# A transformer layer's projection stage: four weight buffers fed from two queues, and the rounding split otherwise between ScalarE and VectorE

## The chip, the cores and the metric

The kernel runs on all 8 cores of one Trainium2 chip. Each core computes one of the 8 batch items with the same program, and the cores exchange nothing. The time of a run is that of its slowest core, in microseconds (us) on the device. The engines of a core are named as in the profile: PE (TensorE, matmuls), PEld (its weight loads), DVE (VectorE), ACT (ScalarE), POOL (GpSimd) and SP (SyncE). DMAs can be issued from ACT, POOL and SP.

## The reference

For one batch item of 2048 tokens with 1024 channels, the reference computes a layer with two parallel branches on the same normalised input:

```
xn  = layernorm(x)
out = x + attention(xn; wq, wk, wv, wo, 16 heads of 64) + ffn(xn; w1, conv, w2)

act_quant(a)    = clip(round(a * s), -128, 127) / s,   s = 127 / max|a| of the row
weight_quant(w) = clip(round(w * s), -1, 1) / s,       s = 1 / mean|w| of the matrix
ffn(a) = silu(conv3(act_quant(a) @ weight_quant(w1).T) + conv_b), quantised, @ weight_quant(w2).T
```

w1 is 4096 x 1024 and w2 is 1024 x 4096. The scale of `weight_quant` is a mean over the whole matrix, so the weights of the feed-forward branch are read once to form the mean and a second time to be rounded to -1, 0 or 1.

## The kernel before

The program is a sequence of stages. Each stage gives every engine its own list of instructions, and the lists are tied together by semaphores; a name such as `wqv` below is a semaphore, and its value is a count of finished instructions (or 16 for each DMA that has landed). An engine runs its list strictly in order, so an instruction that waits holds up all that stand behind it on that engine. The same holds for DMAs: each is issued by one engine, at its place in that engine's list.

**Stage 1** (`p1_*`) normalises and quantises x in 16 tiles of 128 tokens, and transposes the tiles into `xnT` and `xqT`. Beside it ACT reads w1 and w2 for the first time, in 64 chunks of 128 x 1024 f32 (32 of w1, 32 of w2), and sums their absolute values. The chunks go into the three slots of the buffer `wf`. For each x tile ACT also computes the sum of squares (L215), whose full-size output goes into `sqtrash` and is read by nobody.

**Stage 2** (`p2_*` with `wq_scalar` and `wq_store`) is where the change lies. Two streams of work are woven together.

- The projections q and k. They consist of 16 blocks, numbered r (8 column blocks of wq, then 8 of wk). POOL loads the weights of block r into one of the two slots of `wblk` (`p2_gload`, L445; f32 in memory, cast to bf16 on the way). A block has four groups, n = 4r to 4r+3, of eight matmuls (L471), one group for each 512 tokens. Each group ends in one of three slots of `psA`, and DVE evacuates it into `qT` or `kT` (L520).
- The second pass over w1 and w2, again in 64 chunks `ch`. ACT issues the load of a chunk into one of three slots of `wf` (`qdma`, L383), and scales it, adding the large constant `meff` (L391), which rounds to an integer. DVE subtracts the constant and takes the maximum with -1 (L505), then the minimum with 1 and writes bf16 into one of two slots of `wqb` (L509); the two together are `wclip(ch)`. SP stores that slot to memory, in `w1q_stage` or `w2q_stage` (L413).

DVE's list joins the two streams: evacuation of group n, then `wclip(n)`, then the next evacuation. POOL may load block r once the evacuations of block r-2 are done:

```
if r >= 2:
    g.wait_ge(sem("p2ev"), 4 * (r - 1))
```

and ACT loads chunk ch+2 once `wclip(ch)` is done:

```
s.wait_ge(sem("wqv"), 2 * (ch - 1))      # in qdma(ch)
```

Then the projection v follows: four loads of `wvq` by POOL (L451), each used by 16 groups of eight matmuls of half the width (L487) and one for the bias (L492), evacuated by DVE (L530).

**Stage 3** (`p3_*`) is attention: scores (L593, L596), exponentials on ACT (L618), context (L563, L567). Its first matmul waits for all of stage 2, the stores of the rounded weights among them. **Stage 3.5** (`p35_*`) is the output projection, and **stage 4** (`p4_*`) the feed-forward branch with the rounded weights. In stage 4, ACT already does in two instructions what the quantiser needs, adding `meff` (L745) and then `meffneg` (L750).

Of the kernel before, what the change touches and what calls it, by code (L numbers as in the profile page):

```python
# [33 lines left out]
def _build():  # L34
# [24 lines left out]
    def sem(name):  # L59
        if name not in semn:  # L60
            semn[name] = E(nc.semaphore(name))
            cnt[name] = 0
        return semn[name]
# [34 lines left out]
    def w1_src(ch):  # L98
        r, h = ch // 4, ch % 4
        return w1_d[r * 128:(r + 1) * 128, h * 1024:(h + 1) * 1024]  # L100

    def w2_src(ch):
        return w2_d[ch * 128:(ch + 1) * 128, :]
# [41 lines left out]
    g_xnT = nc.sbuf_tensor("xnT", [128, NCH * 2048], BF16)  # L145
    xnT = g_xnT.__enter__()
    xnTv = xnT.ap().rearrange("p (c t) -> p c t", c=NCH)
    g_sqtrash = nc.sbuf_tensor("sqtrash", [128, 1024], F32)
    sqtrash = g_sqtrash.__enter__()
    g_wf = nc.sbuf_tensor("wf", [128, 3 * 1024], F32)  # L150
    wf = g_wf.__enter__()
    g_x_t = nc.sbuf_tensor("x_t", [128, 2 * 1024], F32); x_t = g_x_t.__enter__()
    g_xn_t = nc.sbuf_tensor("xn_t", [128, 2 * 1024], F32); xn_t = g_xn_t.__enter__()
# [36 lines left out]
    def p1_scalar(s):  # L190
        NW = W1CH + W2CH

        def wdma(ch):
            if ch >= 2:
                s.wait_ge(sem("wabs"), ch - 1)
            src = w1_src(ch) if ch < W1CH else w2_src(ch - W1CH)
            s.dma_start(out=wf[:, (ch % 3) * 1024:(ch % 3 + 1) * 1024],
                        in_=src).then_inc(sem(f"wl{ch % 3}"), 16)
            inc(f"wl{ch % 3}", 16)

        def wabs(ch):
            acc = wsum1[:, ch:ch + 1] if ch < W1CH else wsum2[:, ch - W1CH:ch - W1CH + 1]
            s.wait_ge(sem(f"wl{ch % 3}"), 16 * (ch // 3 + 1))
            s.activation(out=wf[:, (ch % 3) * 1024:(ch % 3 + 1) * 1024],  # L204
                         in_=wf[:, (ch % 3) * 1024:(ch % 3 + 1) * 1024],
                         func=AF.Abs, accum_out=acc).then_inc(sem("wabs"), 1)
            inc("wabs")

        wdma(0); wdma(1)
        for i in range(NT):  # L210
            b = i % 2
            s.wait_ge(sem(f"xl{b}"), 16 * (i // 2 + 1))
            if i >= 1:
                s.wait_ge(sem("p1sq"), i)
            s.activation(out=sqtrash[:], in_=x_t[:, b * 1024:(b + 1) * 1024],  # L215
                         func=AF.Square,
                         accum_out=stt[:, b * 16 + 0:b * 16 + 1]).then_inc(sem("p1sq"), 1)
            inc("p1sq")
            for ch in (4 * i, 4 * i + 1):
                wabs(ch)  # L220
                if ch + 2 < NW:
                    wdma(ch + 2)
            s.wait_ge(sem("p1v"), 18 * i + 5)
            s.activation(out=stt[:, b * 16 + 3:b * 16 + 4],
                         in_=stt[:, b * 16 + 2:b * 16 + 3],
                         func=AF.Sqrt).then_inc(sem("p1sqrt"), 1)
            inc("p1sqrt")
            for ch in (4 * i + 2, 4 * i + 3):
                wabs(ch)
                if ch + 2 < NW:  # L230
                    wdma(ch + 2)
# [139 lines left out]
    g_wqb = nc.sbuf_tensor("wqb", [128, 2 * 1024], BF16)  # L371
    wqb = g_wqb.__enter__()

    def wq_scalar(s):
        NW = W1CH + W2CH
        s.wait_ge(sem("wmv"), WSC)
        wlbase = [cnt[f"wl{j}"] for j in range(3)]

        def qdma(ch):
            if ch >= 2:  # L380
                s.wait_ge(sem("wqv"), 2 * (ch - 1))
            src = w1_src(ch) if ch < W1CH else w2_src(ch - W1CH)
            s.dma_start(out=wf[:, (ch % 3) * 1024:(ch % 3 + 1) * 1024],  # L383
                        in_=src).then_inc(sem(f"wl{ch % 3}"), 16)
            inc(f"wl{ch % 3}", 16)

        qdma(0); qdma(1)
        for ch in range(NW):
            scl = sw1c if ch < W1CH else sw2c
            s.wait_ge(sem(f"wl{ch % 3}"), wlbase[ch % 3] + 16 * (ch // 3 + 1))  # L390
            s.activation(out=wf[:, (ch % 3) * 1024:(ch % 3 + 1) * 1024],  # L391
                         in_=wf[:, (ch % 3) * 1024:(ch % 3 + 1) * 1024],
                         func=AF.Identity,
                         bias=meff[:, 0:1], scale=scl[:, 0:1]).then_inc(sem("wqs"), 1)
            inc("wqs")
            if ch + 2 < NW:
                qdma(ch + 2)
    on("scalar", wq_scalar)


    def wq_store(q):
        for ch in range(W1CH + W2CH):
            b = ch % 2
            q.wait_ge(sem("wqv"), 2 * (ch + 1))
            if ch < W1CH:
                r, h = ch // 4, ch % 4
                dst = w1q_d[h * 8:(h + 1) * 8, :, r * 128:(r + 1) * 128].rearrange(
                    "j p m -> p j m")
                src = wqb[:, b * 1024:(b + 1) * 1024].rearrange("p (j m) -> p j m", j=8)
            else:  # L410
                dst = w2q_d[(ch - W1CH) * 128:(ch - W1CH + 1) * 128, :]
                src = wqb[:, b * 1024:(b + 1) * 1024]
            q.dma_start(out=dst, in_=src).then_inc(sem(f"wqst{b}"), 16)  # L413
            inc(f"wqst{b}", 16)
# [18 lines left out]
    def p2_gload(g):  # L433
        g.dma_start(out=bvb[:], in_=bv_d[:]).then_inc(sem("p2bv"), 16)
        inc("p2bv", 16)
        g.wait_ge(sem("p1xq"), NT)
        g.wait_ge(sem("p1tpm"), 2 * NT)
        g.wait_ge(sem("p1sq"), NT)
        for pi, wd in enumerate([wq_d, wk_d]):
            for m in range(8):  # L440
                r = pi * 8 + m
                b = r % 2
                if r >= 2:
                    g.wait_ge(sem("p2ev"), 4 * (r - 1))
                g.dma_start(out=wblk[:, b * 1024:(b + 1) * 1024],  # L445
                            in_=wcol_src(wd, m)).then_inc(sem(f"p2wl{b}"), 16)
                inc(f"p2wl{b}", 16)
        for quar in range(4):
            if quar >= 1:
                g.wait_ge(sem("p2vev"), 16 * quar)  # L450
            g.dma_start(out=wvq[:],  # L451
                        in_=wv_d[quar]).then_inc(sem("p2vl"), 16)
            inc("p2vl", 16)
# [43 lines left out]

    def p2_vec(v):
        def wclip(ch):
            b3 = ch % 3  # L500
            b = ch % 2
            v.wait_ge(sem("wqs"), ch + 1)
            if ch >= 2:
                v.wait_ge(sem(f"wqst{ch % 2}"), 16 * (ch // 2))
            v.tensor_scalar(wf[:, b3 * 1024:(b3 + 1) * 1024],  # L505
                            wf[:, b3 * 1024:(b3 + 1) * 1024],
                            meff[:, 0:1], -1.0, OP.subtract, OP.max).then_inc(sem("wqv"), 1); inc("wqv")
            v.wait_ge(sem("wqv"), val("wqv"))
            v.tensor_scalar(wqb[:, b * 1024:(b + 1) * 1024],  # L509
                            wf[:, b3 * 1024:(b3 + 1) * 1024],  # L510
                            1.0, None, OP.min).then_inc(sem("wqv"), 1); inc("wqv")

        for pi, (dstv, bc) in enumerate([(qTv, bqc), (kTv, bkc)]):
            for m in range(8):
                r = pi * 8 + m
                for qb in range(4):
                    n = r * 4 + qb
                    slot = n % 3
                    v.wait_ge(sem("p2mm"), n + 1)
                    v.tensor_scalar(dstv[:, m, qb * 512:(qb + 1) * 512],  # L520
                                    psA[:, slot * 512:(slot + 1) * 512],
                                    bc[:, m:m + 1], None, OP.add).then_inc(sem("p2ev"), 1); inc("p2ev")
                    wclip(n)
        v.memset(v_v[:, :, :, 64:65], 1.0).then_inc(sem("p2vo"), 1); inc("p2vo")
        for quar in range(4):
            for ti in range(NT):
                r = quar * NT + ti
                slot = r % 3
                v.wait_ge(sem("p2vmm"), r + 1)
                v.tensor_copy(v_v[:, ti, 4 * quar:4 * quar + 4, 0:64],  # L530
                              psA[:, slot * 512:slot * 512 + 256].rearrange(
                                  "p (h d) -> p h d", h=4)).then_inc(sem("p2vev"), 1); inc("p2vev")
# [2 lines left out]
    P2VEV = val("p2vev")  # L535
    P2VO = val("p2vo")

    for _g in (g_wvq, g_wblk, g_wqb, g_wf, g_sqtrash, g_xnT):
        _g.__exit__(None, None, None)

    g_ctx = nc.sbuf_tensor("ctx", [128, NCH * 2048], BF16); ctx = g_ctx.__enter__()
# [3 lines left out]
    g_probs = nc.sbuf_tensor("probs", [128, 3 * 1024], BF16, side="right"); probs = g_probs.__enter__()  # L545

    def p3_tensor(t):
        t.wait_ge(sem("wqst0"), WQST0)
        t.wait_ge(sem("wqst1"), WQST1)
        t.wait_ge(sem("p2vo"), P2VO)  # L550
        t.wait_ge(sem("p2ev"), P2EV)
        t.wait_ge(sem("p2vev"), P2VEV)
# [70 lines left out]
    on("scalar", p3_scalar)  # L623

    def p3_vec(v):
        for hp in range(NHP):
            for qb in range(NQB):
                it = hp * NQB + qb
# [556 lines left out]
```

## Time and profile before

| | us |
|---|---|
| runs of the kernel before | 2369.14, 2371.54, 2379.24 |
| median of them | 2371.54 |
| the profiled execution | 2372.38 |
| its span, first to last instruction of its slowest core (core 6) | 2370.8 |
| spans of its other cores | 2355.4 to 2370.1 |
| busy on core 6: PE | 1505.0 (63%) |
| ACT | 1072.3 (45%) |
| DVE | 1019.2 (43%) |
| POOL | 101.7 (4%) |

The trace is of core 6. Times in it are counted from the start of its span. The profiled execution lies 0.8 us above the median of the runs, and its span 1.6 us below its own time. No engine is near full over the whole span, so the busy shares say little; what bounds a stage is read from the waits within it. An answer of the trace gives for an instruction its start, its duration, the engine and line, the tiles (output <- inputs), the shape, a count where several were merged, and in brackets how long the engine sat idle before it and what released it. "PEclk" is the granted clock of TensorE as a share of its full 2.4 GHz.

### The profile page before, as it was taken

The page shows a single profiled execution, that of the slowest core. Times are in us where ns is not written, and L with a number is a line of the kernel's source. Part 1 is how long each engine was busy: PE and PEld are TensorE (multiplying, and loading weights), DVE is VectorE, ACT ScalarE, POOL GpSimd, SP SyncE. Part 2 cuts the span into 40 slices and gives each one's busy share as a digit, 9 for nine tenths or more (in the row PEclk, how much of TensorE's full clock was granted, in tenths as well). Part 3 has the DMA queues.
Part 4 walks back from the last instruction along what each step waited for, and adds up shares of the span by engine and source line. Part 5 has one row for each costly group of instructions (what it writes and reads, how often), then busy time and mean ns, then how long its engine had stood idle before and what let it go on. Part 6 is the DMA issues. An engine that isn't in the chain of part 4 may idle for free.

```text
span 2370.8 us, 24089 instructions; the slowest of 8 cores (2355.4 to 2370.8 us)
## 1 busy us (share of the span) xinstructions
PE 1505.0 (63%) x6986; PEld 549.7 (23%) x6986; DVE 1019.2 (43%) x1455; ACT 1072.3 (45%) x1268; POOL 101.7 (4%) x193
## 2 busy tenths in 40 slices
PE   0111655557877777777777769765676666765766
PEld 0111211124311111111111113332222322332222
DVE  5666445542223232322222222567842783387033
ACT  3443223310476767676767720235630661175034
POOL 0000000000000000000000000111100110011000
PEclk9999889877888989899898879988888778887878
DMA  6764788741000000000000020222234224322434
GB/s 180 186 204 145 174 204 215 220 129 19 1 1 0 1 1 0 1 1 0 1 1 0 1 45 1 58 71 76 67 85 148 60 67 142 96 75 76 139 109 142
DMA packets 117953, 186.31 MB, mean 79 GB/s; under 512 B 44482, under 2 KB 77379, under 8 KB 117828
## 3 DMA queue, kind: packets, MB, share of 16 engines
q10 hardware_dynamic: 36864, 83.90, 12.6%
q0 software_dynamic: 16864, 50.35, 8.5%
q1 hardware_dynamic: 64100, 50.52, 7.3%
q8 instruction: 63, 1.03, 0.2%
q14 instruction: 62, 0.51, 0.1%
HBM read 167.95 MB, written 25.17 MB: 81 GB/s over the span
## 4 chain that ended last, share of the span: by engine, by line
PE 36%; DMA 19%; ACT 19%; DVE 16%; issue 8%; ACTq 1%; DVEq 1%; SPq 0%; POOL 0%; POOLq 0%
DMA wf<-w_t 12%; ACT probs L618 12%; PE psA L813 5%; PE psC L860 5%; PE psC L563 4%; PE psA L593 4%; DVE amax L985 4%; PE psA L487 3%; PE psC L567 3%; DMA w2q_sb<-w2q_stage 3%; PE psA L671 3%; ACT wf L391 2%; PE psC L577 2%; DVE u_sb L1004 2%; DVE denrow L634 2%
## 5 line engine op out<-in xcount | busy, mean ns | idle before, releaser
L618 ACT ACTIVATE probs<-psA,bias_exp 128x1024 bf16<-128x1024 f32 x512 | 553.6, 1113 | 213.8 <-PE psA L596 208.4
L813 PE MATMUL psA<-xqT,w1q_sb 128*128 128x512 bf16 x1024 | 293.6, 438 | 155.2 <-DVE u_sb L1009 90.2
L563 PE MATMUL psC<-probs,v_sb 128*65 128x512 bf16 x512 | 212.9, 416 | 112.8 <-ACT probs L618 97.8
L630 DVE CAST ctx<-psC 64x512 bf16<-64x512 f32 x32 | 21.8, 682 | 499.7 <-PE psC L567 499.7
L471 PE MATMUL psA<-xnT,wblk 128*128 128x512 bf16 x512 | 150.1, 447 | 110.2 <-DVE qT L520 57.3
L593 PE MATMUL psA<-qT,kT 64*128 64x512 bf16 x512 | 215.0, 420 | 0.8 <-DVE v_sb L530 0.8
L596 PE MATMUL psA<-qT,kT 64*128 64x512 bf16 x512 | 215.1, 420 | 0.0
L860 PE MATMUL psC<-w2q_sb,hq 128*128 128x512 bf16 x576 | 168.4, 404 | 71.2 <-DMA w2q_sb<-w2q_stage 40.1
L567 PE MATMUL psC<-probs,v_sb 128*65 128x512 bf16 x512 | 211.2, 412 | 0.0
L723 ACT ACTIVATE u_sb<-psA,cws 128x512 f32<-128x512 f32 x128 | 87.3, 682 | 263.5 <-PE psA L818 262.6
L745 ACT ACTIVATE qscr<-qscr,meff 128x512 f32<-128x512 f32 x128 | 91.8, 717 | 229.4 <-DVE qscr L1020 216.6
L813 PEld LDWEIGHTS psA<-xqT,w1q_sb 128*128 128x128 bf16 x1024 | 101.2, 107 | 284.4 <-issue 216.2
L1004 DVE SCALAR_TENSOR_TENSOR u_sb<-psA,cws,u_sb 128x512 f32<-128x512 f32 x128 | 95.9, 749 | 89.7 <-ACT u_sb L723 89.7
L637 DVE RECIPROCAL rtile<-psC 128x512 f32<-128x512 f32 x32 | 107.5, 3358 | 61.9 <-PE psC L579 61.9
L183 PE MATMUL psB<-identb_s,xqb_t 128*128 128x128 bf16 x128 | 16.2, 306 | 167.3 <-DVE xnT L245 167.3
L954 DVE TENSOR_TENSOR out_t<-xr_t,y_attn 128x512 f32<-128x512 f32 x32 | 22.0, 689 | 227.5 <-PE psD L860 198.2
L563 PEld LDWEIGHTS psC<-probs,v_sb 128*65 128x65 bf16 x512 | 57.1, 112 | 263.3 <-issue 263.3
L204 ACT ACTIVATE wf<-wf 128x1024 f32<-128x1024 f32 x64 | 67.7, 1057 | 98.0 <-DMA wf<-w_t 94.4
L577 PE MATMUL psC<-denrow,onesr_s 1*64 1x512 f32 x64 | 49.3, 861 | 96.8 <-DVE denrow L634 96.8
L593 PEld LDWEIGHTS psA<-qT,kT 64*128 64x128 bf16 x512 | 47.8, 94 | 265.4 <-issue 265.4
L985 DVE TENSOR_REDUCE amax<-h_act 128x512 f32<-128x2048 f32 x28 | 103.0, 3679 | 5.7 <-ACT h_act L734 5.7
L1020 DVE TENSOR_TENSOR qscr<-h_act,shb_sb 128x512 f32<-128x512 f32 x128 | 87.6, 685 | 37.9 <-ACT qscr L745 37.3
(134 smaller groups left out, 1927.9 us busy)
## 6 DMA issues: line engine op xcount, KB each, us to landing
wf<-w_t ACTq DMA_DIRECT2D x128, 512.0 KB, 4.8
w1q_sb<-w1q_stage POOLq DMA_DIRECT2D x128, 256.0 KB, 2.9
w2q_sb<-w2q_stage SPq DMA_DIRECT2D x128, 128.0 KB, 2.2
w2q_sb<-w2q_stage ACTq DMA_DIRECT2D x128, 128.0 KB, 2.2
x_t<-x SPq DMA_DIRECT2D x16, 512.0 KB, 6.9
w1q_stage<-wqb SPq DMA_DIRECT2D x32, 256.0 KB, 5.9
w2q_stage<-wqb SPq DMA_DIRECT2D x32, 256.0 KB, 3.8
xr_t<-x POOLq DMA_DIRECT2D x32, 256.0 KB, 4.2
```

The source lines that it names most:

```text
L471: mm = t.matmul(ps, wblk[:, b * 1024 + cc * 128:b * 1024 + (cc + 1) * 128], xnTv[:, cc, qb * 512:(qb + 1) * 512], start=(cc == 0), stop=(c ...
L563: t.matmul(psC[0:65, 0:512], v_sb[:, kcj * 1040 + hAj * 65:kcj * 1040 + hAj * 65 + 65], probs[:, pslot * 1024:pslot * 1024 + 512], start=( ...
L567: mm = t.matmul(psC[0:65, 512:1024], v_sb[:, kcj * 1040 + hBj * 65:kcj * 1040 + hBj * 65 + 65], probs[:, pslot * 1024 + 512:pslot * 1024 + ...
L577: t.matmul(psC[0:64, 1024:1536], onesr[0:1, 0:64], denrow[0:1, 0:512], start=True, stop=True)
L593: t.matmul(sA, kTv[0:64, hp, kc * 128:(kc + 1) * 128], qTv[0:64, hp, qb * 512:(qb + 1) * 512], start=True, stop=True, tile_position=(0, 0))
L596: mm = t.matmul(sB, kTv[64:128, hp, kc * 128:(kc + 1) * 128], qTv[64:128, hp, qb * 512:(qb + 1) * 512], start=True, stop=True, tile_positi ...
L618: s.activation(out=probs[:, pslot * 1024:(pslot + 1) * 1024], in_=psA[:, pp * 1024:(pp + 1) * 1024], func=AF.Exp, scale=0.125, bias=bias_e ...
L637: v.reciprocal(rtile[:], psC[:, 1024:1536]).then_inc(sem("p3nv"), 1); inc("p3nv")
L813: t.matmul(ps[:, 0:512], w1q_sb[:, b * 1024 + cc * 128:b * 1024 + (cc + 1) * 128], xqTv[:, cc, tb * 512:tb * 512 + 512], start=(cc == 0), ...
L860: mm = t.matmul(psm2, hq_v[:, jc, tt * 128:(tt + 1) * 128], w2q_sb[:, b2 * 512:(b2 + 1) * 512], start=(jc == 0), stop=(jc == NJC - 1))
L985: v.reduce_max(amax2[:], hT[:, :, 4 * k:4 * k + 4], axis=AX, apply_absolute_value=True).then_inc(sem("p4fo"), 1)
L1004: v.scalar_tensor_tensor(u_sb[:, ub * 512:(ub + 1) * 512], ps[:, 1:513], cws[:, jc * 3 + 1:jc * 3 + 2], u_sb[:, ub * 512:(ub + 1) * 512], ...
```

## The change

- `wf` gets four slots instead of three. The room comes from `sqtrash`, which goes away: the squares of stage 1 are written into `psA` (PSUM), which is not otherwise used in that stage.
- The second-pass loads go through `qdma2` and wait for the chunk that used the slot four chunks earlier. Even chunks are issued by ACT, odd chunks by POOL, from within the loop of `p2_gload` that also loads `wblk`.
- Subtracting the constant moves from DVE to ACT, as a second activation in place in `wf`. `wclip(ch)` becomes one DVE instruction (maximum and minimum together), so `wqv` counts one for each chunk.
- DVE runs `wclip(n - 2)` after the evacuation of group n, and the last two after the loop.
- POOL additionally waits for all 64 chunks of the first pass (`wabs`) before its loads.
- The waits for the stores of the rounded weights move from PE's list to DVE's list at the start of stage 3.

```diff
-    g_sqtrash = nc.sbuf_tensor("sqtrash", [128, 1024], F32)
-    g_wf = nc.sbuf_tensor("wf", [128, 3 * 1024], F32)
+    g_wf = nc.sbuf_tensor("wf", [128, 4 * 1024], F32)
...
-            s.activation(out=sqtrash[:], in_=x_t[:, b * 1024:(b + 1) * 1024],
+            s.activation(out=psA[:, 0:1024], in_=x_t[:, b * 1024:(b + 1) * 1024],
...
+    def qdma2(ch, eng):
+        src = w1_src(ch) if ch < W1CH else w2_src(ch - W1CH)
+        eng.dma_start(out=wf[:, (ch % 4) * 1024:(ch % 4 + 1) * 1024],
+                      in_=src).then_inc(sem(f"ql{ch % 4}"), 16)
+        inc(f"ql{ch % 4}", 16)
...
     def wq_scalar(s):
         s.wait_ge(sem("wmv"), WSC)
-        qdma(0); qdma(1)
+        qdma2(0, s); qdma2(2, s)
         for ch in range(NW):
...
                          func=AF.Identity,
                          bias=meff[:, 0:1], scale=scl[:, 0:1]).then_inc(sem("wqs"), 1)
             inc("wqs")
-            if ch + 2 < NW:
-                qdma(ch + 2)
+            s.wait_ge(sem("wqs"), val("wqs"))
+            s.activation(out=wf[:, (ch % 4) * 1024:(ch % 4 + 1) * 1024],
+                         in_=wf[:, (ch % 4) * 1024:(ch % 4 + 1) * 1024],
+                         func=AF.Identity,
+                         bias=meffneg[:, 0:1]).then_inc(sem("wqs"), 1)
+            inc("wqs")
+            if ch % 2 == 0 and ch + 4 < NW:
+                s.wait_ge(sem("wqv"), ch + 1)
+                qdma2(ch + 4, s)
...
         g.wait_ge(sem("p1sq"), NT)
+        g.wait_ge(sem("wabs"), NW)
+        odd_next = 1
         for pi, wd in enumerate([wq_d, wk_d]):
             for m in range(8):
...
                 g.dma_start(out=wblk[:, b * 1024:(b + 1) * 1024],
                             in_=wcol_src(wd, m)).then_inc(sem(f"p2wl{b}"), 16)
                 inc(f"p2wl{b}", 16)
+                while odd_next < NW and odd_next <= 4 * r + 5:
+                    if odd_next >= 5:
+                        g.wait_ge(sem("wqv"), odd_next - 3)
+                    qdma2(odd_next, g)
+                    odd_next += 2
...
         def wclip(ch):
-            v.wait_ge(sem("wqs"), ch + 1)
+            v.wait_ge(sem("wqs"), 2 * ch + 2)
             if ch >= 2:
                 v.wait_ge(sem(f"wqst{ch % 2}"), 16 * (ch // 2))
-            v.tensor_scalar(wf[:, b3 * 1024:(b3 + 1) * 1024],
-                            wf[:, b3 * 1024:(b3 + 1) * 1024],
-                            meff[:, 0:1], -1.0, OP.subtract, OP.max).then_inc(sem("wqv"), 1); inc("wqv")
-            v.wait_ge(sem("wqv"), val("wqv"))
             v.tensor_scalar(wqb[:, b * 1024:(b + 1) * 1024],
-                            wf[:, b3 * 1024:(b3 + 1) * 1024],
-                            1.0, None, OP.min).then_inc(sem("wqv"), 1); inc("wqv")
+                            wf[:, b4 * 1024:(b4 + 1) * 1024],
+                            -1.0, 1.0, OP.max, OP.min).then_inc(sem("wqv"), 1); inc("wqv")
...
-                    wclip(n)
+                    if n >= 2:
+                        wclip(n - 2)
+        wclip(NW - 2)
+        wclip(NW - 1)
...
     def p3_tensor(t):
-        t.wait_ge(sem("wqst0"), WQST0)
-        t.wait_ge(sem("wqst1"), WQST1)
...
     def p3_vec(v):
+        v.wait_ge(sem("wqst0"), WQST0)
+        v.wait_ge(sem("wqst1"), WQST1)
```

## Rows read from the trace of the kernel before

**Rows 1.** The page, 40 slices of the span, tenths of busy DMA engines.
```profile
DMA  6764788741000000000000020222234224322434
```

**Rows 2.** Stretches of the span: length, busy us (count) by engine, clock, DMA share.
```profile
238.50:506.70 268.20, 150.09 (x512) 51.29 (x513) 133.62 (x191) 79.85 (x65) 7.95 (x15) 0.85 0.78 202
506.70:615.40 108.70, 87.11 (x576) 54.68 (x576) 28.98 (x67) 0.95 (x1) 1.59 (x3) 0.83 0.11 23
```

**Rows 3.** Waits from 238 to 506: waiter, releaser, total us, times, longest.
```profile
ACT wf L391 <- DMA wf<-w_t: 162.8, 54, 8.9
...
PE psA L471 <- DVE qT L520: 57.3, 28, 3.7
...
PE psA L471 <- DMA wblk<-wq_t: 1.1, 1, 1.1
```

**Rows 4.** Timeline, one chunk's turn near the end of the stage.
```profile
499.44 1.24 ACT L391 ACTIVATE wf<-wf,meff,sw2c 128x1024 f32<-128x1024 f32 x1 [2.61 <-DMA wf<-w_t]
500.85 0.75 DVE L505 TENSOR_SCALAR wf<-wf,meff 128x1024 f32<-128x1024 f32 x1 [1.29 <-ACT wf L391]
501.71 0.69 DVE L509 TENSOR_SCALAR wqb<-wf 128x1024 bf16<-128x1024 f32 x1
502.32 0.74 DVE L520 TENSOR_SCALAR kT<-psA,bkc 128x512 bf16<-128x512 f32 x1
502.48 0.35 ACTq L383 DMA_DIRECT2D wf<-w_t  x1
502.94 1.24 ACT L391 ACTIVATE wf<-wf,meff,sw2c 128x1024 f32<-128x1024 f32 x1 [2.26 <-DMA wf<-w_t]
```

**Rows 5.** Timeline, POOL's wait for an evacuation, and its load.
```profile
255.12 0.75 DVE L520 TENSOR_SCALAR qT<-psA,bqc 128x512 bf16<-128x512 f32 x1
...
256.40 0.53 POOL L445 DMA_DIRECT2D wblk<-wq_t  x1 [20.72 <-DVE qT L520]
```

**Rows 6.** DMA issues from 238 to 381: KB each, us to landing.
```profile
w1q_stage<-wqb SPq DMA_DIRECT2D x31, 256.0 KB, 5.9
wblk<-wq_t POOLq DMA_DIRECT2D x6, 256.0 KB, 6.5
```

**Rows 7.** DMA issues from 381 to 505.
```profile
wblk<-wk_t POOLq DMA_DIRECT2D x6, 256.0 KB, 5.8
wvq<-wv_t POOLq DMA_DIRECT2D x1, 512.0 KB, 11.2
```

**Rows 8.** Tile `wblk`, whole span; then DMA issues from 230 to 238.5.
```profile
DMA to landing us min/median/max: 3.8/6.3/7.7
...
wblk<-wq_t POOLq DMA_DIRECT2D x2, 256.0 KB, 4.1
```

**Rows 9.** Timeline and windows, matmul groups L471 and the granted clock.
```profile
301.78 3.38 PE L471 MATMUL psA<-xnT,wblk 128*128 128x512 bf16 x8 [3.58 <-DVE qT L520]
...
301.70:305.20 3.50, 3.38 (x8) 1.01 (x8) 2.11 (x3) 1.09 (x1) 0.00 (x0) 0.55 0.86 212
309.40:311.50 2.10, 1.89 (x8) 0.71 (x8) 0.67 (x1) 1.24 (x1) 0.53 (x1) 1.00 0.66 124
```

**Rows 10.** Timeline, stage start: first evacuation and first rounding.
```profile
242.24 0.75 DVE L520 TENSOR_SCALAR qT<-psA,bqc 128x512 bf16<-128x512 f32 x1 [3.72 <-PE psA L471]
...
244.65 1.24 ACT L391 ACTIVATE wf<-wf,meff,sw1c 128x1024 f32<-128x1024 f32 x1
```

**Rows 11.** Timeline, projection v: a `wvq` load and the first group after it.
```profile
528.48 0.53 POOL L451 DMA_DIRECT2D wvq<-wv_t  x1 [55.45 <-DVE v_sb L530]
...
534.57 1.87 PE L487 MATMUL psA<-wvq,xnT 128*128 128x256 bf16 x8 [7.16 <-DMA wvq<-wv_t]
```

**Rows 12.** Timeline of ACT in stage 4, a activations one behind the other.
```profile
2312.81 0.72 ACT L750 ACTIVATE hq<-qscr,meffneg 128x512 bf16<-128x512 f32 x1
2313.62 0.72 ACT L745 ACTIVATE qscr<-qscr,meff 128x512 f32<-128x512 f32 x1
2314.44 0.72 ACT L750 ACTIVATE hq<-qscr,meffneg 128x512 bf16<-128x512 f32 x1
```

More of the change, by code:

```diff
@@ L147, in _build @@
     xnTv = xnT.ap().rearrange("p (c t) -> p c t", c=NCH)
-    g_sqtrash = nc.sbuf_tensor("sqtrash", [128, 1024], F32)
-    sqtrash = g_sqtrash.__enter__()
-    g_wf = nc.sbuf_tensor("wf", [128, 3 * 1024], F32)
+    g_wf = nc.sbuf_tensor("wf", [128, 4 * 1024], F32)
     wf = g_wf.__enter__()
@@ L372, in _build @@
     wqb = g_wqb.__enter__()
+    NW = W1CH + W2CH
+    def qdma2(ch, eng):
[3 more added lines that the diff above has]
+        inc(f"ql{ch % 4}", 16)
     def wq_scalar(s):
-        NW = W1CH + W2CH
         s.wait_ge(sem("wmv"), WSC)
[L377 to L385, printed above, removed]
-        qdma(0); qdma(1)
+        qdma2(0, s); qdma2(2, s)
         for ch in range(NW):
             scl = sw1c if ch < W1CH else sw2c
-            s.wait_ge(sem(f"wl{ch % 3}"), wlbase[ch % 3] + 16 * (ch // 3 + 1))
-            s.activation(out=wf[:, (ch % 3) * 1024:(ch % 3 + 1) * 1024],
-                         in_=wf[:, (ch % 3) * 1024:(ch % 3 + 1) * 1024],
+            s.wait_ge(sem(f"ql{ch % 4}"), 16 * (ch // 4 + 1))
+            s.activation(out=wf[:, (ch % 4) * 1024:(ch % 4 + 1) * 1024],
+                         in_=wf[:, (ch % 4) * 1024:(ch % 4 + 1) * 1024],
                          func=AF.Identity,
@@ L395, in wq_scalar @@
             inc("wqs")
-            if ch + 2 < NW:
-                qdma(ch + 2)
+            s.wait_ge(sem("wqs"), val("wqs"))
+            s.activation(out=wf[:, (ch % 4) * 1024:(ch % 4 + 1) * 1024],
+                         in_=wf[:, (ch % 4) * 1024:(ch % 4 + 1) * 1024],
+                         func=AF.Identity,
[4 more added lines that the diff above has]
+                qdma2(ch + 4, s)
     on("scalar", wq_scalar)
@@ L403, in wq_store @@
             b = ch % 2
-            q.wait_ge(sem("wqv"), 2 * (ch + 1))
+            q.wait_ge(sem("wqv"), ch + 1)
             if ch < W1CH:
@@ L499, in wclip @@
         def wclip(ch):
-            b3 = ch % 3
+            b4 = ch % 4
             b = ch % 2
-            v.wait_ge(sem("wqs"), ch + 1)
+            v.wait_ge(sem("wqs"), 2 * ch + 2)
             if ch >= 2:
                 v.wait_ge(sem(f"wqst{ch % 2}"), 16 * (ch // 2))
-            v.tensor_scalar(wf[:, b3 * 1024:(b3 + 1) * 1024],
-                            wf[:, b3 * 1024:(b3 + 1) * 1024],
-                            meff[:, 0:1], -1.0, OP.subtract, OP.max).then_inc(sem("wqv"), 1); inc("wqv")
-            v.wait_ge(sem("wqv"), val("wqv"))
             v.tensor_scalar(wqb[:, b * 1024:(b + 1) * 1024],
-                            wf[:, b3 * 1024:(b3 + 1) * 1024],
-                            1.0, None, OP.min).then_inc(sem("wqv"), 1); inc("wqv")
+                            wf[:, b4 * 1024:(b4 + 1) * 1024],
+                            -1.0, 1.0, OP.max, OP.min).then_inc(sem("wqv"), 1); inc("wqv")
         for pi, (dstv, bc) in enumerate([(qTv, bqc), (kTv, bkc)]):
@@ L536, in _build @@
     P2VO = val("p2vo")
-    for _g in (g_wvq, g_wblk, g_wqb, g_wf, g_sqtrash, g_xnT):
+    for _g in (g_wvq, g_wblk, g_wqb, g_wf, g_xnT):
         _g.__exit__(None, None, None)
```

## The prediction

> **What bounds the kernel now.** I read the page's slices first, then windows by stage, the waits of the stage that is edited, its timeline for one turn, and the DMA issues. The slices show DMA engines seven or eight tenths busy from about 240 us to about 475, and nearly idle right after [rows 1]. The stage of the q and k projections lasts 268.2 us and keeps PE busy for 150 of them [rows 2]; the reader should see that it is not PE's stage. The waits say whose it is: ACT waits 162.8 us for chunks of w1 and w2, and PE 57.3 for DVE's evacuations of q alone; for the weights of a block PE waited once, 1.1 us [rows 3]. So the second pass over the weights paces the projections through DVE's list.
>
> One turn of it, from row to row [rows 4]: rounding on ACT at 499.44, first clip 1.41 later, second clip 0.86 later, ACT's DMA 0.77 after that, next rounding 0.46 later: 3.50 us. With 64 chunks in 268.2 us the mean turn is 4.19, so 0.69 per chunk, 44 us in all, is loads that come later than the turn. A block of four chunks takes 16.8 us now. The stages behind begin when this one ends, and nothing in them is slack that could take up a delay: v's first group stands at the end of this stage, and attention waits for v.
>
> **The change, part by part.**
>
> *Squares into PSUM; `wabs` wait; store waits moved.* 16 squares change only their output, beside a first pass in which ACT waits for DMAs anyway: nothing, and at worst 0.2 us each, 3 us. The first pass is over before POOL's first load (POOL's old wait, for stage 1's transposes, ends later): nothing. The last stores land within some 6 us of their issue [rows 6], about 100 us before attention starts [rows 2]: nothing, on either list.
>
> *Two activations, one clip.* Subtracting on ACT adds 1.24 plus the step between dependent activations. In stage 4 they start 0.81 to 0.82 apart at 0.72 long [rows 12], so the step is 0.09, and an activation of 1.24 [rows 4] makes 1.33. From the second rounding of a chunk to its clip 1.41 again; the one clip is taken at 0.69, the row of the old second one [rows 4]. An even chunk then takes 1.33 + 1.41 + 0.77 + 0.46 = 3.97 up to the next rounding, since ACT waits for the clip before it issues. An odd one takes 2.66, as ACT issues nothing. A pair takes 6.6 where it took 7.0 at best. If loads were never late, 64 chunks would take 212 us in place of 268. That is the gain on offer, 56 us; it holds only if chunks flow without a stop.
>
> *Odd loads in POOL's list.* This is where they stop. Within block r POOL issues the odd chunks up to 4r+5, and for chunk 4r+5 it waits for `wqv` 4r+2, that is for wclip(4r+1). DVE runs that clip right after the evacuation of group 4r+3, the block's last. Behind this wait in POOL's list stands the load of `wblk` for block r+1. Before, that load was issued when block r began and had a block's time to land. Now it is issued when block r is over, so PE stands still for the whole of it, 15 times. Double buffering of `wblk` is lost, although both slots are still there.
>
> I follow one block from the moment its weights land (t = 0):
> - PE starts at 0.2 (from the end of ACT's rounding to DVE's start is 1.41 - 1.24 = 0.17 [rows 4]). The group takes 3.4: after 3.58 us of idling PE had a granted clock of 0.55 and took 3.38, and 1.89 at 1.00, its two levels being 1.2 and 2.4 GHz [rows 9, 11]. DVE waited 3.72 for a first group [rows 10]. First evacuation at 3.9.
> - wclip(4r-2), whose data ACT finished during the stall, at 4.6; ACT issues chunk 4r+2 and rounds 4r-1 at 5.8 (0.77 + 0.46 behind the clip).
> - wclip(4r-1) at 5.8 + 1.33 + 1.41 = 8.55. ACT goes on with 4r at 8.5, wclip(4r) at 11.2. ACT rounds 4r+1 at 12.45, wclip(4r+1) at 15.2, done at 15.9. PE's other three groups and their evacuations fit in between, also at the low clock.
> - POOL wakes 0.53 after what it waits for has ended (255.12 + 0.75, then 256.40), and one DMA costs it 0.53 [rows 5]. So chunk 4r+5 goes at 16.4, `wblk` at 16.95.
> - The load lands L later. The row nearest to it is its own now, 6.5 in the w1 half and 5.8 in the w2 half, in the thick of chunk loads and stores [rows 6, 7]; with nothing else on the queues it was 4.1 [rows 8]. In the new block it stands right behind a chunk of 512 KB and beside one store, while the DMA engines idle more than now. I take 6.1, and for the ends 4.1 and the longest landing of `wblk`, 7.7 [rows 8].
>
> A block then takes 16.95 + 6.1 = 23.05 us against 16.8. The stores don't decide: a w1 store needs 5.9 to land [rows 6], and wclip(4r) may start 6.6 after wclip(4r-2); above some 6 us they would.
>
> The Trainium skill, DMA: Bandwidth & Descriptors (section Anatomy of one DMA), says that a DMA from GpSimd costs a fixed 2.0 us and then its bytes at 436 GB/s. By it the 512 KB read for a block would take about 3.2 us, below the 4.1 of the quiet row, and the chunk ahead some 1.2 more; an L of about 4.4 would bring the sum below to about +65.
>
> *Sum.* ACT's first rounding is at 244.65 now [rows 10], paced by a load issued at the stage's start, as after the change. Then wclip(0) at 247.4, rounding 1 at 248.6, wclip(1) done at 252.05; POOL issues chunk 5 at 252.6 and block 1's weights at 253.1, landed at 259.2. Blocks 1 to 14 take 14 x 23.05 = 322.7, so block 15 starts at 581.9. In it POOL waits for wclip(59), done at 9.25, issues chunk 63 at 9.8 and `wvq` at 10.3. From its issue to the first group that load took 6.1 in quiet, and it took 11.2 to land in traffic [rows 7, 11]; one chunk and a few stores are in flight, so I take 7.5. v starts at 581.9 + 10.3 + 7.5 + 0.25 = 600.0, against 506.7 [rows 2]: 93 us later. Its evacuations stand behind wclip(63), which ends at about 21 in that block, 603: just in time for the first of them, at PE's low clock. From there on all is as before. The profiled execution goes from 2372.4 to 2465.7; the median of the runs is 0.8 lower, so 2465 us.
>
> **The rivals.**
>
> *The load lands faster.* The stage is stretched and moves the same bytes, so the DMA share falls from 0.78 [rows 2] to about 0.58 (by 268 to 361 us). With L = 4.1 [rows 8] the block takes 21.05, `wvq` 5, and v starts 61 us later: 2432. Against it: the chunk just ahead on POOL's own queue.
>
> *The load lands slower, and stores push the clips.* L = 7.7, `wvq` 11.2: v starts 121 us later, 2492; with 0.6 more per block for w1 stores that land late, 2501. For it: `wblk` took 6.5 in the w1 half [rows 6]. Against it: fewer transfers at a time.
>
> *DVE holds POOL up.* An issue of `wblk` took POOL 0.53 while DVE was at work [rows 5], so the issue itself shows no hold. If the transfers behind both POOL issues of a block's end started later by one clip of 0.75 each [rows 4], a block would take 1.5 more, 22 us in all: 2488. The Trainium skill, SBUF — State Buffer (section SBUF: two separate sides), warns of just this: descriptors of GpSimd's DMAs can't be written while VectorE holds a shared port in a two-port mode, which an issue from ScalarE would avoid. It speaks against moving 32 loads to POOL; at the block's end, though, DVE has nothing left to run.
>
> *The other side: the flow holds.* If POOL's list did not stop, the pair of 6.6 us would pace the stage: 212 us, up to 56 less, 2316. The point from which it decides: the time from wclip(4r+1) to the weights' landing would have to be under 16.8 - 15.9 = 0.9 us, where the wake and two issues alone take 1.6 and the load 4.1 or more. Short of that, a block under 16.8 needs 6.3 us out of the chain: even L = 4.1 and full clock for the first group (1.5) leave 2.8 us too much. That would take activations much cheaper than the rows.
>
> **How the numbers follow.** Forecast, L between about 5 and 7 (75 to 110 us later): 0.6. Faster landing: 0.18. Slower landing with late stores, 0.1; POOL held up, 0.06. Flow holds: 0.03. Gain and stall even: 0.03. The range leaves out a little at both ends: 2430 to 2500. A measurement of this kernel can tell about 0.5% from no change. Faster 0.03, within 0.03, slower 0.94.
>
> **What would show it.** In the profile after: v's first group at about 600; a wait of PE for `wblk` with about 15 occurrences of some 7 us or more; POOL's issue of `wblk` right behind an odd chunk, after a clip; PE groups of 3.4 us at the start of blocks; ACT's two activations 1.33 apart; stages behind unchanged in length. It would be wrong if `wblk` were issued before the block's last evacuation, or if a later stage took up the delay.

## The result, and the profile after

The changed kernel is slower. Over ten runs of each, its median is 2467.6 us against 2371.8. One of the ten, at 2495.6 us, ran with one half of the chip at a lower clock; without it the ratio is 1.0399 (95% interval 1.0377 to 1.0420), 95 us more. Forecast were 2465 (2430 to 2500) and a probability of 0.94 for slower.

Where the time went is seen in three views of the changed kernel. Its profiled execution took 2467.9 us, with a span of 2466.2 on core 5. First the slices of the page (tenths of busy DMA engines) and the windows of the projections of q and k and of v, which answer to [rows 1, 2] (length, busy us and count of PE, PEld, DVE, ACT and POOL, granted clock, DMA share, GB/s).

```profile
DMA  6765556545100000000000002023124323522434
```

```profile
239.30:608.80 369.50, 147.27 (x512) 57.19 (x513) 87.13 (x127) 150.28 (x129) 24.49 (x46) 0.69 0.56 146
608.80:716.00 107.20, 87.53 (x576) 54.82 (x576) 28.58 (x67) 0.28 (x1) 1.59 (x3) 0.85 0.11 24
716.00:2466.20 1750.20, 1232.51 (x5632) 417.82 (x5632) 703.69 (x813) 893.24 (x1026) 89.92 (x168) 0.87 0.17 50
```

The edited stage lasts 369.5 us, against 268.2 in [rows 2]. Its matmuls are the same and take no longer; the DMA share has fallen from 0.78 to 0.56 and the granted clock from 0.85 to 0.69. The projection of v lasts 107 us where it lasted 109, and starts 102 us later. What follows v's start is 7 us shorter than before on the slowest cores (1857.4 against 1864.1) and 8 us shorter on average over all eight (1851.1 against 1859.5); so it isn't a matter of the core. Most of it, 5 us, lies in attention (782.6 against 788.0 on average). No run shows why.

The waits of the stage, by total, answer to [rows 3] (waiter, releaser, total us, times, longest).

```profile
POOL wf L376 <- DVE wqb L514: 339.9, 30, 19.1
...
ACT wf L386 <- DVE wqb L514: 205.1, 30, 13.5
PE psA L480 <- DMA wblk<-wk_t: 108.9, 8, 14.3
PE psA L480 <- DMA wblk<-wq_t: 106.6, 8, 17.6
```

PE's wait for a block's weights was 1.1 us, once; now it is 215.5 in 16 turns, one for each block. ACT's wait for chunks, 162.8 us before, has gone but for the first: what the change set out to remove is removed. In its place ACT waits 205 us for clips. POOL waits 340 us for clips, and the weights of the next block stand behind that wait. One block from the timeline (start, duration, engine, line; in brackets the idle time before it and what ended it) shows the order:

```profile
423.96 0.53 POOL L376 DMA_DIRECT2D wf<-w_t  x1 [6.04 <-DVE wqb L514]
424.80 0.53 POOL L449 DMA_DIRECT2D wblk<-wk_t  x1 [0.31 <-issue]
431.00 9.87 PE L480 MATMUL psA<-xnT,wblk 128*128 128x512 bf16 x32 [13.63 <-DMA wblk<-wk_t]
434.68 0.75 DVE L525 TENSOR_SCALAR kT<-psA,bkc 128x512 bf16<-128x512 f32 x1 [11.27 <-PE psA L480]
...
436.60 1.24 ACT L386 ACTIVATE wf<-wf,meff,sw1c 128x1024 f32<-128x1024 f32 x1 [11.69 <-DVE wqb L514]
...
437.94 1.15 ACT L392 ACTIVATE wf<-wf,meffneg 128x1024 f32<-128x1024 f32 x1
438.99 1.23 ACT L386 ACTIVATE wf<-wf,meff,sw2c 128x1024 f32<-128x1024 f32 x1
439.26 0.69 DVE L514 TENSOR_SCALAR wqb<-wf 128x1024 bf16<-128x1024 f32 x1 [0.99 <-ACT wf L392]
...
445.51 0.69 DVE L514 TENSOR_SCALAR wqb<-wf 128x1024 bf16<-128x1024 f32 x1 [2.52 <-ACT wf L392]
...
446.76 0.53 POOL L376 DMA_DIRECT2D wf<-w_t  x1 [5.72 <-DVE wqb L514]
447.28 0.55 POOL L449 DMA_DIRECT2D wblk<-wk_t  x1
```

PE does the block's 32 matmuls in one go at 431.00, then stands idle for some 12 us, for the clips and the load. The last clip ends at 446.2, POOL wakes at 446.76, issues the odd chunk first and the weights at 447.28. The DMA issues (KB each, median us to landing) show what the load then takes, first from 238 to 381, then from 381 to 600; they answer to [rows 6, 7].

```profile
wf<-w_t ACTq DMA_DIRECT2D x13, 512.0 KB, 5.9
w1q_stage<-wqb SPq DMA_DIRECT2D x22, 256.0 KB, 4.7
wf<-w_t POOLq DMA_DIRECT2D x11, 512.0 KB, 6.5
wblk<-wq_t POOLq DMA_DIRECT2D x6, 256.0 KB, 7.3
...
wblk<-wk_t POOLq DMA_DIRECT2D x8, 256.0 KB, 6.3
```

And the two ends of the stage, the first rounding (it answers to [rows 10]) and v's first load and group (to [rows 11]):

```profile
248.75 1.24 ACT L386 ACTIVATE wf<-wf,meff,sw1c 128x1024 f32<-128x1024 f32 x1
...
601.52 0.55 POOL L460 DMA_DIRECT2D wvq<-wv_t  x1
...
608.81 1.87 PE L496 MATMUL psA<-wvq,xnT 128*128 128x256 bf16 x8 [7.46 <-DMA wvq<-wv_t]
```

### The profile page after: what moved, and what is told of

It reads as the page before. It is cut to its first block, busy times and chain, and to the rows that moved or that the text cites. A ratio compares the mean times of both kernels' runs of the same rounds, so it can differ in the third digit from the quotient of the medians.

```text
span 2466.2 us, 24088 instructions; the slowest of 8 cores (2441.4 to 2466.2 us)
## 1 busy us (share of the span) xinstructions
PE 1501.3 (61%) x6986; PEld 556.2 (23%) x6986; DVE 972.2 (39%) x1391; ACT 1139.3 (46%) x1332; POOL 118.4 (5%) x225
## 3 DMA queue, kind: packets, MB, share of 16 engines
q8 instruction: 63, 1.03, 0.2%
## 4 chain that ended last, share of the span: by engine, by line
PE 38%; ACT 19%; DVE 16%; DMA 15%; issue 10%; ACTq 1%; DVEq 1%; POOL 0%; SPq 0%; POOLq 0%
ACT probs L624 12%; PE psA L821 5%; PE psC L868 5%; PE psC L569 4%; DMA wf<-w_t 4%; PE psA L599 4%; DVE amax L993 3%; PE psA L496 3%; PE psC L573 3%; PE psA L679 3%; DMA w2q_sb<-w2q_stage 2%; ACT wf L386 2%; PE psA L480 2%; DMA wblk<-wk_t 2%; DMA wblk<-wq_t 2%
## 5 line engine op out<-in xcount | busy, mean ns | idle before, releaser
L821 PE MATMUL psA<-xqT,w1q_sb 128*128 128x512 bf16 x1024 | 284.9, 428 | 156.8 <-DVE u_sb L1017 91.7
L480 PE MATMUL psA<-xnT,wblk 128*128 128x512 bf16 x512 | 147.3, 459 | 215.5 <-DMA wblk<-wk_t 108.9
L480 PEld LDWEIGHTS psA<-xnT,wblk 128*128 128x128 bf16 x512 | 57.2, 114 | 305.2 <-issue 268.2
```

The lines of the kernel that those rows point to most:

```text
L480: mm = t.matmul(ps, wblk[:, b * 1024 + cc * 128:b * 1024 + (cc + 1) * 128], xnTv[:, cc, qb * 512:(qb + 1) * 512], start=(cc == 0), stop=(c ...
L821: t.matmul(ps[:, 0:512], w1q_sb[:, b * 1024 + cc * 128:b * 1024 + (cc + 1) * 128], xqTv[:, cc, tb * 512:tb * 512 + 512], start=(cc == 0), ...
```

## The experiments

The theory was that the loss is the load of a block's weights, which POOL issues only when the block before is over. Rival 1: the second activation on ACT costs it. Rival 2: chunk loads issued by POOL cost it, as they are slower or hold each other up. Ten kernels were run, one of them (e8) twice, each beside the kernel before on the same chip. Kernels of different chips are compared by their ratios to it, and a difference of ratios is given in us of the kernel before.

| | ratio to before | 95% interval |
|---|---|---|
| the change | 1.0399 | 1.0377 to 1.0420 |
| e1: odd loads lag a block | 0.9887 | 0.9857 to 0.9917 |
| e2: before, weights late | 1.0272 | 1.0245 to 1.0299 |
| e3: before, new split | 1.0060 | 1.0043 to 1.0076 |
| e4: weights ahead of the odd chunk | 1.0299 | 1.0278 to 1.0319 |
| e5: e1, four slots for stores | 0.9821 | 0.9772 to 0.9870 |
| e6: loads from SP, four slots | 0.9801 | 0.9768 to 0.9833 |
| e7: the change, PE kept at work | 1.0329 | 1.0299 to 1.0358 |
| e8: loads from SP, two slots | 0.9764 | 0.9721 to 0.9807 |
| e11: e8 again | 0.9741 | 0.9706 to 0.9776 |
| e9: even from SP, odd from POOL | 0.9817 | 0.9781 to 0.9852 |
| e10: e8 with the old split | 0.9785 | 0.9751 to 0.9819 |

### e1: only the place in POOL's list

```diff
-                while odd_next < NW and odd_next <= 4 * r + 5:
+                while odd_next < NW and odd_next <= 4 * r + 1:
```

The one load left over (chunk 63) goes behind the first `wvq`.

> The changed kernel with one thing different: POOL's odd chunk loads lag by one block, so that no load of block weights stands behind a clip of the block before. Theory (the loss is the block weights' load, issued only when the block before is over): PE's waits for wblk, 215 us, go; the projection stage is then paced by ACT's pairs (about 6.3 us) or by the DMA engines (0.78 busy over 268 us is 209 us of work), so v starts 30 to 50 us earlier than in the kernel before, and the run takes 2320 to 2345 us. Rival 1 (the second activation on ACT is what costs) and rival 2 (chunk loads issued by POOL are what costs): the run stays above the kernel before, 2400 us or more.

Measured: 1.1% faster than before, 27 us, with median 2354.5 beside 2381.6. The kernel before took 10 us more on this chip than on the first; by the ratio, the result lies at the upper end of the 2320 to 2345 expected. One number in POOL's list turns a loss of 4.0% into a gain; both rivals fall as the main cause. The stage takes 240.8 us (236.0 to 476.8), 27 less than before, a little short of the 30 to 50 expected. PE still waits for `wblk`, 73 us in 13 turns, but that is no longer what sets the end. The waits of e1:

```profile
DVE wqb L518 <- DMA w1q_stage<-wqb: 41.9, 16, 5.0
PE psA L484 <- DMA wblk<-wq_t: 36.7, 6, 7.5
PE psA L484 <- DMA wblk<-wk_t: 36.0, 7, 5.9
```

The chain that ended last within its stage (shares by line, 240 to 480 us) names whom DVE waits for. It is the stores' landing, because a clip needs the slot of the chunk two before.

```profile
by line: DMA w1q_stage<-wqb 44.8%; DMA w2q_stage<-wqb 34.5%; DVE wqb L518 9.4%; DMA wf<-w_t 3.8%; ACT wf L386 3.1%; issue 3.0%; ACT wf L392 2.0%; ACT L386 0.5%; ACTq L376 0.5%; DVE kT L529 0.3%; DVEq L517 0.3%; SPq L406 0.2%; ACTq L391 0.0%
```

The median landings in e1, from 240 to 340 us, also price the issuer directly: the same chunk, by ACT and by POOL.

```profile
wf<-w_t ACTq DMA_DIRECT2D x12, 512.0 KB, 6.7
w1q_stage<-wqb SPq DMA_DIRECT2D x23, 256.0 KB, 6.0
wf<-w_t POOLq DMA_DIRECT2D x11, 512.0 KB, 6.1
```

A chunk issued by POOL lands no later than one issued by ACT. The Trainium skill, DMA: Bandwidth & Descriptors (section Issuing engines are not separate DMA queues), says that the DMAs of all issuers run on the same 16 engines, and that issuing from several of them saves only issue time. This trace agrees as far as the landings go (6.1 against 6.7 us).

### e2: the stall alone, in the kernel before

```diff
-                if r >= 2:
-                    g.wait_ge(sem("p2ev"), 4 * (r - 1))
+                if r >= 1:
+                    g.wait_ge(sem("p2ev"), 4 * r)
```

> The kernel before with one thing different: POOL loads the weights of block r only after the last evacuation of block r-1 (three slots, two clips on DVE, all chunk loads from ACT as before). Theory: this alone gives most of the loss: a block of about 21.5 to 22.5 us against 16.8, so 72 to 85 us more, 2443 to 2457 us. Rivals 1 and 2 (the split or POOL's chunk loads cost): under 20 us more, since ACT's chunk work goes on during the stall.

Measured: 2444.3 beside 2381.6, a ratio of 1.0272, which is 65 us; the stage, 332.7 us, is 64.5 longer than before. The late load alone gives two thirds of the loss, with the old split and without a single chunk load from POOL. PE's waits look like the change's, and so does a block:

```profile
PE psA L471 <- DMA wblk<-wq_t: 98.4, 8, 17.5
PE psA L471 <- DMA wblk<-wk_t: 85.4, 8, 11.7
```

```profile
400.89 9.04 PE L471 MATMUL psA<-xnT,wblk 128*128 128x512 bf16 x31 [12.21 <-DMA wblk<-wq_t]
404.57 0.75 DVE L520 TENSOR_SCALAR qT<-psA,bqc 128x512 bf16<-128x512 f32 x1 [8.01 <-PE psA L471]
...
415.50 0.53 POOL L445 DMA_DIRECT2D wblk<-wk_t  x1 [21.22 <-DVE qT L520]
...
421.67 4.57 PE L471 MATMUL psA<-xnT,wblk 128*128 128x512 bf16 x12 [11.74 <-DMA wblk<-wk_t]
```

This block takes 20.8 us, and the mean from block 1's start to block 15's is 20.9. Expected were 21.5 to 22.5, and the 72 to 85 us made from them were too many.

### e3: the split alone, in the kernel before

```diff
+            s.wait_ge(sem("wqs"), val("wqs"))
+            s.activation(out=wf[...], in_=wf[...],
+                         func=AF.Identity, bias=meffneg[:, 0:1]).then_inc(sem("wqs"), 1)
...
-            v.tensor_scalar(wf[...], wf[...], meff[:, 0:1], -1.0, OP.subtract, OP.max)
-            v.tensor_scalar(wqb[...], wf[...], 1.0, None, OP.min)
+            v.tensor_scalar(wqb[...], wf[...], -1.0, 1.0, OP.max, OP.min)
```

> The kernel before with one thing different: the constant is subtracted by a second activation, and the clip is one DVE instruction (three slots and queues as before). A turn becomes 1.33 + 1.32 + 0.77 + 0.46 = 3.88 us against 3.50, of which the late chunk loads (0.69 per chunk now) hide part. Theory: 0 to 15 us more, 2371 to 2387. Rival 1 (the split is what costs): 60 us or more.

Measured: 0.6%, 14 us more (2395.8 beside 2381.6), as expected and no more than that. With three slots and ACT waiting for each clip before it issues, the second activation makes the turn longer; it isn't the cause of the 95.

### e4: the odd chunk behind the weights

```diff
+                if r >= 1:
+                    g.wait_ge(sem("wqv"), 4 * r - 2)
                 g.dma_start(out=wblk[...], in_=wcol_src(wd, m))
-                while odd_next < NW and odd_next <= 4 * r + 5:
+                while odd_next < NW and odd_next <= 4 * r + 3:
```

> The changed kernel with one thing different: at a block's end, POOL issues the next block's weights ahead of the odd chunk instead of behind it; both still wait for the same clip. If the chunk just ahead delays the landing, the block loses 0.53 (one issue) and 1 to 1.5 of transfer: 20 to 30 us less than the changed kernel, 2437 to 2448. If the chunk ahead costs only its issue: 8 us less, 2460. If the queue does not matter and it is DVE that holds POOL's transfers up: nothing or 8.

Measured: 1.0299 against the change's 1.0399, 1.0% or 24 us less. The median landing of `wblk` fell from 6.9 to 5.7 (tile view of each; e4's is shown), and one issue of 0.53 fell away: 1.7 us by 15 blocks is 26. The slowest cores aren't an exception: over the eight cores the medians are 6.2 to 6.9 in the changed kernel and 5.1 to 5.8 in e4. So the chunk just ahead costs part of its transfer too, as was expected of that case.

```profile
DMA to landing us min/median/max: 3.6/5.7/7.0
```

### e7: what the low clock costs

56 matmuls into an unread PSUM bank stand behind the last group of each of blocks 0 to 14; they are extra work.

```diff
+                if r < 15:
+                    for k_ in range(56):
+                        t.matmul(psD[:, 0:512], xnT[...], xnT[...], start=True, stop=True)
```

> The changed kernel with 56 matmuls of 128 x 512 added behind the last group of each of blocks 0 to 14, into a PSUM bank that nobody reads (12 us of work at the full clock, inside an idle stretch of about 14 us). They only keep PE's clock up while it waits for weights. Theory: the first group behind the stall takes 1.9 us instead of 3.4 and stands on the path, so a block is 1.5 us shorter: 22 us less than the changed kernel, ratio to before 1.029 to 1.033. Rival (the first group is hidden, or the clock is lowered later for the added work): within 8 us of the changed kernel, or above it.

Measured: 1.0329, 0.7% or 17 us less than the change, with 56 x 15 matmuls more. Two blocks in a row show why it isn't the full 22: once the clock was still at 1.00 when the weights came, once it had fallen (windows of the two, each with a block's matmuls, columns as in the first windows above).

```profile
476.40:483.40 7.00, 6.96 (x33) 3.21 (x34) 2.52 (x4) 2.98 (x3) 0.00 (x0) 1.00 0.34 108
498.30:507.00 8.70, 8.62 (x33) 3.60 (x34) 3.08 (x5) 3.52 (x3) 0.00 (x0) 0.80 0.28 90
```

In the timeline the first evacuation starts 2.0 us behind PE's start in the one and 3.1 in the other, where it is 3.7 in the changed kernel. The idle stretch ahead was 2.5 and 2.8 us. Of the 15 blocks behind fillers, 8 have their first evacuation 2.0 us behind PE's start, the others 3.0 to 3.7; the differences to 3.7 add up to 15 of the 17 us.

### e5, e6, e8, e11: what bounds the flow once the stall is gone

e5 is e1 with four slots for rounded chunks, two of them in `w2q_sb`:

```diff
+    def wslot(b):
+        return wqb[:, b * 1024:(b + 1) * 1024] if b < 2 else \
+            w2q_sb[:, (b - 2) * 1024:(b - 1) * 1024]
...
-            b = ch % 2
+            b = ch % 4
```

> e1_lag_odd with one thing different: the rounded chunks go through four slots instead of two (slots 2 and 3 lie in w2q_sb, which is not used before stage 4). In e1 DVE waited 72 us for stores to land (41.9 in the w1 half, 30.2 in the w2 half). Theory: once the block weights come early, these waits are what is left over the DMA engines' own work of about 209 us (0.78 of 268); they go, the projection stage takes 215 to 225 us instead of 240, and the run takes 15 to 25 us less than e1: ratio to before 0.978 to 0.983. Rival (the DMA engines were already what bounds e1, and the stores are slow because of it): within 8 us of e1.

Measured: 0.9821, 0.66% or 16 us below e1, at the lower end of what was expected; the intervals just overlap. DVE's waits for stores fell from 69 us to 26, but the DMA share rose to 0.97 between 240 and 340 us, and the stores now take 10.1 and 12.1 us to land (from the two buffers) where they took 6.0 in e1: the waiting moved into the DMA engines.

e8 keeps two slots, gives POOL its old list, and lets SP issue all chunk loads, each behind the store it must follow anyway:

```diff
     def wq_store(q):
+        q.wait_ge(sem("wabs"), NW)
+        for ch in range(4):
+            qdma2(ch, q)
...
             q.dma_start(out=dst, in_=src).then_inc(sem(f"wqst{b}"), 16)
+            if ch + 4 < NW:
+                qdma2(ch + 4, q)
```

ACT's list loses its loads and its waits for clips. e6 is e8 with the four slots of e5.

> As e5 (four slots of each buffer), but all 64 chunk loads are issued by SP, each right behind the store of the chunk whose slot it takes; POOL's list is that of the kernel before and ACT issues and waits for no clip. Theory: ACT's turn falls to 2.4 us a chunk, under the DMA engines' 3.3, so the stage is bound by these: as e5 or up to 8 us below. Rival 2 (POOL as issuer slows the loads): 15 us or more below e5.

> As e6 but with the two slots for rounded chunks that the changed kernel has. It differs from e1 only in who issues the chunk loads (SP instead of ACT and POOL). Theory (the issuer does not matter, the place in the list does): within 8 us of e1, bound by the stores' landing as there. Rival 2 (POOL's loads are slower by nature): 15 us or more below e1.

Measured: 0.9801 for e6, close to e5, which is what was expected of DMA engines that are full; and 0.9764 for e8, 1.2% or 29 us below e1. The rule written down for e8 would give that to rival 2, but the kernel differs from e1 in more than the issuer, which I had overlooked: ACT no longer stops for a clip at even chunks, and the first four chunks are loaded before the stage starts. Its windows (columns as above) show what bounds it:

```profile
240.00:340.00 100.00, 69.00 (x239) 26.36 (x240) 36.44 (x55) 62.80 (x53) 3.33 (x7) 0.83 0.93 204
370.00:450.00 80.00, 55.05 (x212) 20.55 (x210) 36.68 (x54) 62.98 (x54) 3.98 (x7) 0.89 0.96 293
```

A DMA share of 0.93 and 0.96 leaves next to nothing; DVE waits 120 us for stores in e8 with two slots, and four slots (e6) bring nothing. So these waits look like a symptom of full DMA engines, not of too few slots; no run changed what the DMA engines have to move, so that they are the bound is argued from these two.

### e9 and e10: two parts of e8

e9 is e1 with only the even chunks moved to SP; e10 is e8 with one activation and two clips.

```diff
+            if ch % 2 == 0 and ch + 4 < NW:
+                qdma2(ch + 4, q)                       # e9, in wq_store
...
-            s.activation(out=wf[...], in_=wf[...], func=AF.Identity, bias=meffneg[:, 0:1])
+            v.tensor_scalar(wf[...], wf[...], meff[:, 0:1], -1.0, OP.subtract, OP.max)    # e10
```

> e1_lag_odd with one thing different: SP issues the even chunks, each right behind the store of the chunk whose slot it takes, so ACT neither waits for clips nor issues; odd chunks still come from POOL, lagged. It lies between e1 (1.1% faster than before) and e8 (2.4%). Theory (e1 is slower than e8 because ACT stops for a clip at each even chunk, 78 us of its waits): as e8, within 10 us. Rival (loads issued by POOL are slower, or POOL's list issues them late): as e1, some 25 us above e8.

> e8_sp_two_slots with the kernel before's split: one activation on ACT, subtract-and-max and min as two DVE instructions. Theory: once all loads come from SP, neither ACT (2.4 us a chunk with two activations, 1.2 with one) nor DVE (2.1 with two clips) is slower than the 3.3 us that the DMA engines need for a chunk's traffic, so the split is worth nothing: within 8 us of e8. Rival (the split brings part of e8's gain): 15 us or more above e8.

> e8_sp_two_slots once more, beside e9 and e10 on one chip: ratio to before 0.972 to 0.981, as measured first. It is to serve as their reference.

Measured: e11 0.9741, within its expected 0.972 to 0.981. e9 0.9817: 0.7% or 17 us below e1 and 0.8% or 18 above e11, so neither expectation holds whole. Part of e1's distance from e8 is ACT's stop at even chunks and the early load of the even ones; the rest comes with POOL's odd loads, although POOL's loads land no later than SP's there (7.4 against 9.2 us, from 240 to 340). Whether it is their place in the list or their start within the stage wasn't separated. e10 0.9785: 0.4% or 10 us above e11, with overlapping intervals, between what the two theories gave. Whether the new split is worth anything is not settled by it.

## Why the prediction was right

**The stall.** The reading of POOL's list was right, and it carries the result: 16 waits of PE for `wblk`, POOL's issue of the weights behind an odd chunk, behind the last clip; undoing the place alone (e1) takes away the loss, and the late load alone, in the kernel before (e2), gives 65 of the 95 us. The split gives 14 (e3) and the chunk ahead 24 (e4). These add up to 103; the better-fed chunk flow gave back the rest, or they overlap; that wasn't separated.

**The block.** 23.05 us were forecast. Between the first and the last of the 14 steps from block 1's weights (issued at 256.95) to block 15's (585.54) it is 23.47: 23.98 in the q half and 22.96 in the k half. Two errors hid in it, of opposite sign. From PE's start to the next issue 16.75 were forecast, and it is 16.28 in the block shown. The second activation takes 1.15 instead of 1.24, and the next rounding starts 1.05 behind it, so that a chunk costs ACT 2.37 to 2.39 and not 2.66. And the load lands in 7.3 and 6.3 where 6.1 was taken. That value lay near the mean of two rows at a DMA share of 0.78, with the quieter bus and the chunk ahead named as opposite influences; the chunk ahead outweighed the quiet. e4, without the chunk ahead, has 5.7, where the kernel before has 6.3 [rows 8].

**The start.** The first rounding was forecast at 244.65 and came at 248.75. Of these 4.1 us, 1.1 are that ACT issues its first loads that much later on this core (239.66 against 238.59), which is within the scatter of the cores: their stages begin at 230 to 239 in the profile before. The prediction took the first load's time from the kernel before; but POOL has issued two odd chunks just ahead by then, and ACT's first two loads took a median of 8.2 us to land instead of 5.2 (first line before, second after, at the stage's start).

```profile
wf<-w_t ACTq DMA_DIRECT2D x2, 512.0 KB, 5.2
wf<-w_t ACTq DMA_DIRECT2D x2, 512.0 KB, 8.2
```

This term, 3.0 us, was left out. The order of the two is the same on every core: from ACT's issue to its first load's arrival it is 4.4 to 5.5 us before and 6.0 to 8.5 after.

**The first group at the low clock.** Forecast were 3.4 us at the clock of [rows 9], and 1.5 per block as its price. The first evacuation stands 3.7 behind PE's start, against 2.0 in the blocks of e7 that kept the clock. That is 1.7 per block, so the price was about right; e7 gives back 17 of the 22 us because its fillers held the clock in 8 of 15 blocks only.

**The end.** `wvq` to v's first group: 7.75 forecast, 7.3 measured. v starts at 608.8, forecast 600.0; of the 8.8, 5.9 are 14 blocks at 0.42 each, 4.1 the first rounding, and the rest goes the other way. That the total came out within 3 us of the forecast is partly luck: what follows v's start was 7 us shorter than in the profile before, where the prediction had it unchanged.

**The rivals.** The faster landing (L = 4.1) and the slower one (7.7 with late stores) didn't come; DVE waited for a store once, 4.1 us. The fit that the Trainium skill, DMA: Bandwidth & Descriptors (section Anatomy of one DMA), gives for GpSimd's DMAs would have made L about 4.4, an estimate; no landing median of `wblk` here came near it except in the quiet row of before (4.1). Of DVE holding POOL up nothing was seen: in e1 POOL's loads land as fast as ACT's, and the reordering in e4 was worth 24 us where that rival gave it 8 at most. The flow that holds was priced at 212 us for the stage, with the DMA engines left out of the sum. Their busy time before is 209 us (0.78 of 268), and the best kernel here has a stage of 211 us in e8 (241.5 to 452.4) and of 201 in its repeat e11 (232.3 to 433.1). So the price of the other side had about the right size, for another reason than the one given: its 212 was ACT's pace, and ACT, which costs 2.4 us a chunk there, doesn't set it.

## What to carry to other kernels

Before a wait is put into an engine's list, write down every transfer that stands behind it, and ask when each was issued before: a double buffer lost this way shows nowhere in the buffers' sizes. A load that must follow a store's event fits into the list of the engine that waits for the event anyway; here SP's list took all 64 chunk loads, and that version (e8, e11) is 2.4 to 2.6% faster than the kernel before, 6% faster than the change. When waits on single transfers seem to bound a stage, read the DMA share first: at 0.93 and above (e8), two more slots (e6) brought nothing.

## What the runs showed of the hardware

- A load issued just ahead delays the next one's landing, beside its issue time: the weights' median landing is 6.9 us behind a 512 KB chunk and 5.7 ahead of it (6.2 to 6.9 and 5.1 to 5.8 over the cores). The two needn't be of one issuer: ACT's first loads took 8.2 us behind two chunks and a block's weights from POOL, and 5.2 behind two blocks' weights alone.
- POOL starts an issue 0.53 to 0.56 us behind the end of the clip that it waits for, ACT and SP 0.07 to 0.1; an issue costs POOL 0.53 us, ACT 0.35 to 0.39.
- An activation of 128 x 1024 f32 with a bias alone takes 1.15 us, with bias and a scale read from a tile 1.23 to 1.24. An activation whose data is ready starts 1.05 us behind the start of the 1.15 one ahead of it, before that one has ended.
- The squares written to PSUM took 1.03 us each, to SBUF 1.06.
- In e7, PE idle for 2.5 and for 2.8 us behind full work found its clock once still at 1.00 and once lowered (0.80 on average over the block that followed).
